# Attention's last product as three rounded products, and new orders of issue, in a fused attention and feed-forward kernel

## What was changed

q's result of the exponential step stays in the buffer `eq`; VectorE writes its rounded part `qTh`, and GpSimd the rest, `qTl`. M is split by ScalarE (`Mh`, the old copy with a rounded type) and VectorE (`Ml`). `attend` makes six fp32r products where it made two float32 ones. In the head the constant products `keep_busy` are gone, the loads are issued in another order, and `lbT` and two bias rows lie in buffers that are used later. The orders of issue on all engines, and the lists of bank uses, are new.

```diff
-        qT = [sb(f"qT{c}", [P, S]) for c in range(NC)]
+        qTh, qTl = ([sb(f"{n}{c}", [P, S], F32R) for c in range(NC)] for n in ("qTh", "qTl"))
-        lbT = sb("lbT", [P, NL, NC, P])
-        M = sb("M", [P, NC, D])
+        Mh, Ml = (sb(n, [P, NC, D], F32R) for n in ("Mh", "Ml"))
+            def q_lower(i, h, m):
+                pool.wait_ge(q_high, nth(i, 2 * NC, h * NC + m))
+                pool.tensor_tensor(qTl[m][:, half(h)], eq[:, m, :], qTh[m][:, half(h)].bitcast(F32), ALU.subtract
+                                   ).then_inc(q_low[m], 1)
             def q_exp(i, h, m, at):
-                if h:
-                    act.wait_ge(q_ready, nth(i, 2 * NC, m))
+                if h or at != HEAD:
+                    act.wait_ge(q_low[m], i * 2 + h)
             def m_copy(i, at):
-                act.activation(M[:].rearrange("p c d -> p (c d)"), RB[r][:], ACT.Copy).then_inc(m_ready, 1)
+                act.activation(Mh[:].rearrange("p c d -> p (c d)"), RB[r][:], ACT.Copy).then_inc(m_high, 1)
             def q_elu(i, h, m, at):
-                dve.scalar_tensor_tensor(qT[m][:, half(h)], eq[:, m, :], 1.0, RB[r][:], ALU.min, ALU.max
+                dve.scalar_tensor_tensor(eq[:, m, :], eq[:, m, :], 1.0, RB[r][:], ALU.min, ALU.max
                                          ).then_inc(q_ready, 1)
+            def q_higher(i, h, m):
+                dve.wait_ge(q_ready, nth(i, 2 * NC, h * NC + m))
+                dve.tensor_scalar(qTh[m][:, half(h)], eq[:, m, :], 1.0, 0.0, ALU.mult, ALU.add).then_inc(q_high, 1)
+            def m_lower(i, at):
+                dve.wait_ge(m_high, nth(i, 1, 0))
+                dve.tensor_tensor(Ml[:].rearrange("p c d -> p (c d)"), RB[r][:],
+                                  Mh[:].rearrange("p c d -> p (c d)").bitcast(F32), ALU.subtract).then_inc(m_ready, 1)
...
             def attend(i, p, at):
-                pe.wait_ge(q_ready, nth(i, 2 * NC, p // 2 * NC + NC - 1))
+                for m in range(NC):
+                    pe.wait_ge(q_low[m], nth(i, 2, p // 2))
                 pe.wait_ge(m_ready, nth(i, 1, 0))
+                pairs = [(q, w, c) for q, w in ((qTl, Mh), (qTh, Ml), (qTh, Mh)) for c in range(NC)]
                 for t in range(2):
-                    for c in range(NC):
-                        ins = pe.matmul(RB[r][:, t * D:(t + 1) * D], qT[c][:, (2 * p + t) * P:(2 * p + t + 1) * P],
-                                        M[:, c, :], start=(c == 0), stop=(c == NC - 1))
+                    for n, (q, w, c) in enumerate(pairs):
+                        ins = pe.matmul(RB[r][:, t * D:(t + 1) * D], q[c][:, (2 * p + t) * P:(2 * p + t + 1) * P],
+                                        w[:, c, :], start=(n == 0), stop=(n == len(pairs) - 1))
                 ins.then_inc(rot_full[r], 1)
...
-            def keep_busy():
-                pe.wait_ge(consts, CONSTS)
-                for n in range(4):
-                    pe.matmul(FB[1][1][:, n * P:(n + 1) * P], ident[:], mean_w[:], start=True, stop=True)
             def head():
                 lb_transpose()
-                keep_busy()
-                keep_busy()
                 vec_transpose()
-                keep_busy()
-                keep_busy()
+                bias_mean()
                 weight_transpose(0)
...
```

More of the change, by code:

```diff
@@ L189, in block_kernel @@
         BD = sb("BD", [P, NC * P])
-        M = sb("M", [P, NC, D])
+        Mh, Ml = (sb(n, [P, NC, D], F32R) for n in ("Mh", "Ml"))
         Y = sb("Y", [P, 2, 2, D])
+        lbT = [RES[:, HT + l, :].rearrange("p (c n) -> p c n", c=NC) for l in range(4)] + [
+            BD[:].rearrange("p (c n) -> p c n", c=NC), G[:, 0, :].rearrange("p (c n) -> p c n", c=NC)]
         la = Y[:].rearrange("p a t d -> p (a t) d")[:, 0:NBLK, :]
-        b_qk, b_v = G[0:2].rearrange("p c d -> p (c d)"), M[0:1, 0, :]
+        b_qk, b_v = eq[0:2, 0, :], Y[0:1, 1, 1, :]
         bank = [ctx.enter_context(nc.psum_tensor(f"bank{n}", [P, BANK], F32)) for n in range(8)]
@@ L239, in block_kernel @@
                 "guess_sq_ready", "guess_off_ready", "rk_ready", "kh_ready", "g_done", "g_copied"))
-        eq_ready, q_ready, bd_ready, m_ready = (
-            sem(n) for n in ("eq_ready", "q_ready", "bd_ready", "m_ready"))
+        eq_ready, q_ready, q_high, bd_ready, m_high, m_ready = (
+            sem(n) for n in ("eq_ready", "q_ready", "q_high", "bd_ready", "m_high", "m_ready"))
+        q_low = [sem(f"q_low{m}") for m in range(NC)]
         y_ready, ln2_stats, ln2_mean, ln2_var, ln2_rstd, z_ready, res_ready = (
@@ L323, in head @@
                 load_codes(0)
+                load_projection(0, Wq, w_q)
+                load_x(0, 1)
+                load_projection(1, Wk, w_k)
                 load_projection(2, Wv, w_v)
-                load_projection(1, Wk, w_k)
+                load_row(bo_r, bo.unsqueeze(0))
                 load_codes(1)
-                load_projection(0, Wq, w_q)
+                load_codes(2)
                 load_out()
-                load_x(0, 1)
-                load_row(bo_r, bo.unsqueeze(0))
-                load_codes(2)
                 load_row(gamma_r, gamma.unsqueeze(0))
@@ L451, in head @@
                 dequantise(1)
+                ln1_root(0, 1)
                 dequantise(2)
                 dequantise(3)
-                ln1_root(0, 1)
                 dequantise(4)
+                dequantise(5)
                 qk_lower(0)
                 qk_lower(1)
-                base_xn(0, 0, HEAD)
                 add_squares(0, 0, 0)
                 add_squares(0, 1, 0)
+                base_xn(0, 0, HEAD)
                 ffn_root(0, 0, 0)
                 ffn_root(0, 1, 0)
[L463 to L466, removed]
                 base_xn(0, 1, HEAD)
                 base_xn(0, 2, HEAD)
+                base_xn(0, 3, HEAD)
+                g_lower(pool, 0, 0, 0, 0)
+                g_lower(pool, 0, 0, 0, 1)
+                g_lower(pool, 0, 1, 0, 0)
                 h_lower(pool, 0, 0, 0, 0)
+                q_lower(0, 0, 0)
                 h_lower(pool, 0, 0, 0, 1)
+                add_squares(0, 0, 1)
+                q_lower(0, 0, 1)
                 h_lower(pool, 0, 1, 0, 0)
                 h_lower(pool, 0, 1, 0, 1)
-                add_squares(0, 0, 1)
+                ffn_root(0, 0, 1)
                 add_squares(0, 1, 1)
-                ffn_root(0, 0, 1)
-                base_xn(0, 3, HEAD)
+                q_lower(0, 1, 0)
                 ffn_root(0, 1, 1)
-                ln1_root(1, 0)
                 g_lower(pool, 0, 0, 1, 1)
@@ L485, in head @@
                 ffn_root(0, 0, 2)
+                q_lower(0, 1, 1)
+                add_squares(0, 1, 2)
                 ln1_root(1, 1)
-                add_squares(0, 1, 2)
-                ln2_root(0, 1)
                 ffn_root(0, 1, 2)
@@ L498, in body @@
                 add_squares(i, 0, 0)
+                base_xn(i, 0, BODY)
                 ffn_root(i, 0, 0)
-                base_xn(i, 0, BODY)
                 base_xn(i, 1, BODY)
+                base_xn(i, 2, BODY)
                 add_squares(i, 1, 0)
-                base_xn(i, 2, BODY)
+                base_xn(i, 3, BODY)
                 ffn_root(i, 1, 0)
@@ L507, in body @@
                 g_lower(pool, i, 1, 0, 0)
+                h_lower(pool, i, 0, 0, 1)
                 h_lower(pool, i, 0, 0, 0)
-                h_lower(pool, i, 0, 0, 1)
+                h_lower(pool, i, 1, 0, 1)
                 h_lower(pool, i, 1, 0, 0)
-                h_lower(pool, i, 1, 0, 1)
                 add_squares(i, 0, 1)
+                q_lower(i, 0, 0)
+                ffn_root(i, 0, 1)
                 add_squares(i, 1, 1)
-                ffn_root(i, 0, 1)
-                base_xn(i, 3, BODY)
+                q_lower(i, 0, 1)
                 ffn_root(i, 1, 1)
+                ln1_root(i + 1, 0)
+                q_lower(i, 1, 0)
                 g_lower(pool, i, 0, 1, 1)
-                ln1_root(i + 1, 0)
                 g_lower(pool, i, 1, 1, 0)
@@ L522, in body @@
                 add_squares(i, 0, 2)
+                q_lower(i, 1, 1)
                 ln2_root(i, 0)
                 ffn_root(i, 0, 2)
+                add_squares(i, 1, 2)
                 ln1_root(i + 1, 1)
-                add_squares(i, 1, 2)
+                ln2_root(i, 1)
                 ffn_root(i, 1, 2)
+                g_lower(pool, i, 0, 2, 0)
                 g_lower(pool, i, 0, 2, 1)
-                g_lower(pool, i, 0, 2, 0)
-                ln2_root(i, 1)
+                g_lower(pool, i, 1, 2, 0)
                 g_lower(pool, i, 1, 2, 1)
-                g_lower(pool, i, 1, 2, 0)
                 ln2_root(i, 2)
@@ L538, in tail @@
                 base_xn(i, 0, TAIL)
+                base_xn(i, 1, TAIL)
                 ffn_root(i, 0, 0)
-                base_xn(i, 1, TAIL)
+                add_squares(i, 1, 0)
                 base_xn(i, 2, TAIL)
-                add_squares(i, 1, 0)
+                base_xn(i, 3, TAIL)
```

(178 more changed lines are left out.)

180 lines of the change are left out of this document (88 added, 92 removed), and 19 rows, old and new, of tables (BODY_USES, HEAD_USES, TAIL_USES).

## What the kernel has to compute

```python
xn  = layernorm(x)
# attention, 16 heads of 16
q   = elu(heads(xn @ Wq + bq)) + 1
k   = elu(heads(xn @ Wk + bk)) + 1;  k = k / sqrt(sum(k*k) + 1e-6)
att = (q @ k.T) @ heads(xn @ Wv + bv)          # no softmax
att = layernorm(xn + merge(att) @ Wo + bo) * gamma + beta
# feed-forward, three blocks of two linear layers
h = xn
for j in range(3):                             # w = dequantised 4-bit codes, plus lora_b @ lora_a
    h = h + linear(gelu(layernorm(linear(h, 2*j))), 2*j + 1)
out = x + att + h
```

## Baseline

| | before |
|---|---|
| time, median of 3 | 617.35 us (617.32 to 617.86) |
| profiled execution, its own time | 618.35 us |
| its span | 616.5 us |
| TensorE matmul (PE) busy | 589.8 us, 96% |
| VectorE (DVE) busy | 522.0 us, 85% |
| ScalarE (ACT) busy | 403.9 us, 66% |
| GpSimd (POOL) busy | 374.9 us, 61% |
| granted TensorE clock, mean | 0.997 of full speed |
| chain of waits that ended last, TensorE's share | 71% |

### One profiled run, no edit

The page is one execution under the profiler, slowest core; times in us unless marked ns, Lnnn a source line. Parts: engine busy times, 40 slices in busy tenths (PEclk is TensorE's granted clock), DMA queues, the critical chain, the costliest instruction groups (busy, mean ns, idle before and its releaser), DMA issues.

```text
span 616.5 us, 10218 instructions
## 1 busy us (share of the span) xinstructions
PE 589.8 (96%) x3285; PEld 497.9 (81%) x3285; DVE 522.0 (85%) x1164; ACT 403.9 (66%) x619; POOL 374.9 (61%) x361
## 2 busy tenths in 40 slices
PE   4999999999999999999999999999999999999985
PEld 4787889788897879878797788978899687987875
DVE  2779889798888989898897988979798888989697
ACT  2777656839767577766768487674877667685641
POOL 5556655765655766557557566557575576566644
PEclk9999999999999999999999999999999999999998
DMA  8003001500022000500004000230004000020001
GB/s 275 28 2 132 6 2 43 162 2 0 1 109 97 0 0 25 163 16 0 0 34 170 0 0 0 82 123 0 0 0 176 28 0 0 34 102 1 1 1 70
DMA packets 11461, 29.02 MB, mean 47 GB/s; under 512 B 2592, under 2 KB 4272, under 8 KB 11440
## 3 DMA queue, kind: packets, MB, share of 16 engines
q1 hardware_dynamic: 10960, 28.35, 13.4%
q10 hardware_dynamic: 480, 0.41, 0.2%
HBM read 20.37 MB, written 8.39 MB: 47 GB/s over the span
## 4 chain that ended last, share of the span: by engine, by line
PE 71%; issue 9%; POOL 8%; DVE 6%; ACT 4%; DMA 1%; POOLq 0%; SPq 0%; DVEq 0%; ACTq 0%
PE bank L1478 19%; PE bank L1484 9%; PE bank L1605 8%; PE bank L1594 7%; PE bank L1649 6%; PE bank L1616 4%; PE bank L1551 4%; POOL gl L262 3%; PE bank L1570 3%; PE bank L1561 2%; PE bank L1578 2%; PE bank L1538 2%; PE bank L1471 2%; ACT L630 1%; POOL hTl L267 1%
## 5 line engine op out<-in xcount | busy, mean ns | idle before, releaser
L262 POOL TENSOR_TENSOR gl<-fw,gh 128x512 fp32r<-128x512 f32 x80 | 103.4, 1308 | 48.7 <-ACT gh L635 30.0
L620 ACT ACTIVATE fw<-bank,b1c 128x512 f32<-128x512 f32 x96 | 62.2, 685 | 61.8 <-PE bank L1484 61.8
L417 POOL TENSOR_TENSOR sqs<-fw 128x512 f32<-128x512 f32 x48 | 63.5, 1324 | 56.3 <-ACT fw L620 56.3
L923 DVE SCALAR_TENSOR_TENSOR fw<-bank,b1c,rb 128x512 f32<-128x512 f32 x96 | 67.8, 746 | 22.3 <-ACT rb L626 22.2
L267 POOL TENSOR_TENSOR hTl<-hT,hTh 128x512 fp32r<-128x512 f32 x40 | 53.6, 1355 | 48.9 <-ACT hTh L639 34.4
L630 ACT ACTIVATE fw<-fw,vec 128x512 f32<-128x512 f32 x96 | 74.1, 809 | 4.3 <-DVE fw L923 3.8
L392 POOL TENSOR_TENSOR rsf<-vef,neghalf 128x4 f32<-128x4 f32 x48 | 50.0, 1042 | 42.7 <-DVE vef L914 42.0
L1605 PE MATMUL bank<-K,XN 128*128 128x256 f32 x256 | 61.7, 384 | 0.0
L1649 PE MATMUL bank<-M,qT 128*128 128x256 f32 x256 | 60.0, 382 | 0.0
L392 POOL TENSOR_TENSOR rs<-ve,neghalf 128x2 f32<-128x2 f32 (+1 forms) x48 | 40.3, 840 | 31.6 <-DVE ve L1020 20.7
L626 ACT ACTIVATE rb<-bank 128x512 f32<-128x512 f32 x48 | 28.4, 591 | 38.6 <-PE bank L1578 38.6
(11 more groups left out here) (157 smaller groups left out, 1589.6 us busy)
## 6 DMA issues: line engine op xcount, KB each, us to landing
X<-in_L_attn_x_dram SPq DMA_DIRECT2D x16, 512.0 KB, 6.1
RES<-in_L_attn_x_dram SPq DMA_DIRECT2D x16, 512.0 KB, 4.3
out_dram<-RES SPq DMA_DIRECT2D x14, 512.0 KB, 2.8
XNB<-in_L_ffn_qweights_dram SPq DMA_DIRECT2D x2, 512.0 KB, 7.8
out_dram<-RES SPq DMA_DIRECT2D x4, 256.0 KB, 2.1
RES<-in_L_ffn_qweights_dram SPq DMA_DIRECT2D x1, 512.0 KB, 8.8
Y<-in_L_ffn_lora_a_dram ACTq DMA_DIRECT2D x4, 96.0 KB, 5.7
Wp<-in_L_attn_Wv_dram SPq DMA_DIRECT2D x1, 256.0 KB, 8.2
```

The source lines that it names most:

```text
L262: engine.tensor_tensor(gl[:, h, m, :], fw[:, h, m, :], gh[:, h, m, :].bitcast(F32), ALU.subtract).then_inc(g_low[h][m], 1)
L417: pool.tensor_tensor(sqs[:, h, :], fw[:, h, 0, :], fw[:, h, 1, :], ALU.add).then_inc(sqs_ready[h], 1)
L620: act.activation(fw[:, h, m, :], FB[h][m][:], ACT.Square, bias=b1c[:, m, j:j + 1]).then_inc(sq_ready[h], 1)
L923: dve.scalar_tensor_tensor(fw[:, h, m, :], FB[h][m][:], b1c[:, m, j:j + 1], rb[:, h, :], ALU.add, ALU.mult).then_inc(yn_ready[h], 1)
```

## A guess before measuring

The prediction took TensorE to bound the kernel: 617.35 - 9.3 (shorter attends) - 1 (constant products) + 1.5 (waits) = 608.5 us, with a range of 604.5 to 613.0.

## On the chip

Change in run time: -1.2%.

The changed kernel takes 610.65 us (median of 4, 609.91 to 611.00) against 617.61 us before: a ratio of 0.9882, 95% interval 0.9870 to 0.9895. It is faster by 7.0 us. The profiled execution took 611.00 us, its span is 609.3 us, and the granted TensorE clock was 0.999.

The account below looks back on a forecast made before the run.

Parts of the forecast that it names:

- TensorE bounds the kernel: Loop body: TensorE busy 73.76 of 75.00 us, so time it is spared comes off, if others keep it fed.
- What one attend saves: In attend: 12 fp32r products take 1.44 us against 1.73, saving 0.29 us each, 9.3 us over 32 attends.
- What comes back in waits: Feed-forward chain and M: VectorE's added operations may delay steps, M is ready 0.7 us later; 1.5 us taken back.
- The constant products: In the head: they occupied 5.7 us, amid waits for loads and the weight chain; 1 us counted as gain.
- The way to a slower kernel: Between TensorE's steps: VectorE's added 2.5 us a sample stands in full, about 628 us; chance of slower 0.07.

## Review

### Why the time came out so

The change made the kernel faster by 7.0 us, 617.6 to 610.65, in two parts of about the same size: with attend put back to its float32 form inside the changed kernel the time was 614.4 us, so about 3.4 us come from the new orders (the head has 0.1 us of it in the trace), and 3.7 us from the shorter products. Inside the changed kernel the shorter products spare TensorE 8.7 us (attend takes 46.8 us and not 55.5), and 4.8 us of that came back as waits for a chain of other engines, which the longer products had covered.

**That TensorE bounds the kernel, so that what it is spared comes off the time**, was the prediction's base, and it is only half true. This is the step that failed. In the 75 us of a loop body TensorE was busy for 73.76 us, but the 1.24 us of waits were not left-overs: attend stood beside a chain of other engines, and a shorter attend only uncovers that chain. In the changed kernel the place looks like this. TensorE, ScalarE and GpSimd from the last low products (L1531) of a half of the feed-forward to `turn_squares` (L1617), TensorE's step that takes in the summed squares; attend is L1698:

```profile
294.41 1.10 PE L1531 MATMUL bank<-hTl,WTh 128*128 128x512 f32 x4
...
295.35 0.40 PE L1698 MATMUL bank<-Mh,qTl 128*128 128x256 f32 x2
...
295.51 1.24 ACT L640 ACTIVATE fw<-bank,b1c 128x512 f32<-128x512 f32 x2
...
296.75 0.60 PE L1518 MATMUL bank<-ident,XN 128*128 128x128 f32 x4
296.84 1.27 POOL L419 TENSOR_TENSOR sqs<-fw 128x512 f32<-128x512 f32 x1 [3.03 <-ACT fw L640]
...
298.16 0.66 PE L1617 MATMUL bank<-ident,sqs 128*128 128x128 f32 x4 [0.81 <-POOL sqs L419]
```

The squares take ScalarE 1.24 us and their sum takes GpSimd 1.27, one after the other, so `turn_squares` starts 298.16 - 295.35 = 2.81 us after attend does. The twelve products of one attend and a transposition last 2.0 us, and TensorE waits for 0.81. With attend in its float32 form in the same kernel:

```profile
296.60 1.89 PE L1697 MATMUL bank<-Mh,qTh 128*128 128x256 f32 x8
298.33 0.60 PE L1518 MATMUL bank<-ident,XN 128*128 128x128 f32 x4
299.42 0.65 PE L1617 MATMUL bank<-ident,sqs 128*128 128x128 f32 x4 [0.49 <-POOL sqs L419]
```

The distance is 299.42 - 296.60 = 2.82 us, the same. In a loop body, shortening the first of the four attends brings nothing. The old kernel shows the same place with a wait of 0.19 us:

```profile
297.71 1.99 PE L1649 MATMUL bank<-M,qT 128*128 128x256 f32 x8
...
300.33 0.66 PE L1570 MATMUL bank<-ident,sqs 128*128 128x128 f32 x4 [0.19 <-POOL sqs L417]
```

It and the old kernel with only the products shortened agree in the same way: 2.62 us from attend to `turn_squares` in both, with attend at 1.83 and 1.51 us. So not all of the growth from 0.19 to 0.81 us is the products' doing: in the new orders, with attend still in its float32 form, the wait is 0.49 us already. There ScalarE starts the squares 0.2 us later, 0.17 us after attend starts (296.77 against 296.60) where in the old order it starts 0.05 us before it (297.66 against 297.71); without the splitting this stretch is 2.82 us too, so it is the order and not the added work.

A second such place stands at the last attend of a sample, where `spread_rstd`, which takes in the root of the squares' sum, waits for GpSimd to compute it: there the old kernel didn't wait, and with only the products shortened it waits for 0.65 us in a loop body:

```profile
308.77 0.62 PE L1578 MATMUL bank<-ident,rsf 128*128 128x128 f32 x4 [0.65 <-POOL rsf L392]
```

That the uncovered chain is the cause, and not the added work, was shown three ways. The shorter products alone, in the old kernel and with no work added, spared TensorE 7.0 us in attend, its waits grew by 7.1 us, and the kernel was only 2.5 us faster. Without all the roundings and subtractions the changed kernel took 610.1 us, as with them. And 0.47 us of extra products in each loop body of the changed kernel cost 0.11 us beside that chain and 0.46 us in a stretch without waits.

**What one attend saves**, 0.29 us by the rows of k's projection, 9.3 us in 32, was exact as TensorE's time: attend took 56.0 us before and 46.8 after. As kernel time it was mis-sized: 3.7 us in the new orders, 2.5 in the old ones. The Trainium skill, "FP8 and Floating Point Precision", section "TensorE Precision Notes", gives true float32 four passes through the array. The trace comes near that: 8 recorded float32 matmuls, 4 products, took 1.73 us, 0.43 each, about 3.7 times the 0.117 us from one fp32r product of that size to the next.

**What comes back in waits**, 1.5 us in the prediction for VectorE's added steps and the later M, measured 5.4 us after the head's first products, and for another reason. With attend in its float32 form in the changed kernel, with every added step in place, they were 0.6 us more than in the old kernel; the shorter products brought the other 4.8. The added steps themselves were harmless. I had counted 2.5 us a sample on VectorE and the chip took 3.2 (25.3 us in all), since the rounding of q took 617 ns in the mean and not 446. With all the splitting left out the changed kernel was only 0.5 us faster (610.1 us), which the intervals don't tell from nothing.

**The constant products**, counted as 1 us of gain, were worth nothing: without them alone the old kernel took 618.55 us against 617.72. The changed head as a whole took 101.65 us against 102.07, and its first data came 0.9 us earlier.

**The new orders** were given no gain at all in the sum, and brought about 3.4 us together with the new head: 1.9 us in the loop bodies, 1.7 in the tail, 0.1 in the head, by the traces. One thing that they did can be read in the rows. In the old order one `k_hat`, VectorE's step that scales K, ran in every loop body beside GpSimd's sum of the squares and took 1.79 us for 0.68; the product that reads K (L1605) starts 0.06 us after it ends:

```profile
350.04 1.29 POOL L417 TENSOR_TENSOR sqs<-fw 128x512 f32<-128x512 f32 x1
350.08 1.79 DVE L982 TENSOR_TENSOR K<-K,rk 128x512 f32<-128x512 f32 x1
...
351.93 0.92 PE L1605 MATMUL bank<-K,XN 128*128 128x256 f32 x3
```

In the new one none takes over 1.02 us, and the group's busy time fell by 9.5 us, which is part of why VectorE's busy time rose by only 7.9 us, though 25.3 us were added. The first matmul of that product starts 0.32 us before the next one and not 0.22, and no such gap is left in the new orders, so the rows put about 0.1 us on this hold, of the 0.3 us that the new orders brought in each loop body. Where the rest comes from was not tested.

**The way to a slower kernel** that the prediction named, VectorE's added steps in the chain in full, about 628 us, did not happen: without them the changed kernel took 610.1 us, so they are off that chain.

The number forecast, 608.5 us, came near to the 610.65 measured because two errors met, which was luck. The products with the waits behind them were forecast at 7.8 us of gain and brought 3.7; the head and the orders were forecast at 1 us and brought 3.4.

### What to carry to other kernels

A busy share of 98% doesn't say that an engine's time counts everywhere. Before crediting a shorter instruction, look at what its engine waits for next: if the instruction stands between the last input of a chain of other engines and the step that waits for that chain, its time is filler, and shortening it alone returns nothing (0 of 0.33 us at the first attend of a loop body here). The cheap test is to add a known time at that place and the same time elsewhere; the two costs tell which stretches are bound by the engine.

### What the runs showed of the hardware

- **TensorE started at about half pace, and the granted clock doesn't show it.** In the old kernel's head without constant products, groups took 1.91 us for 1.03 us, while the rows by stretch (window, length, TensorE's busy time and count, granted clock, DMA share, GB/s) show the granted clock at 1.00, its upper level of 2.4 GHz:

```profile
12.00:16.00 4.00, 3.92 (x15) 1.00 1.05 376
16.00:20.00 4.00, 4.00 (x10) 1.00 0.12 40
```

  With the constants, 16 of them took 3.62 us, the next 16 took 2.09, and what followed ran at full pace. The loads don't explain the slow start: the DMA share was 1.07 from 10.00 to 12.50 us, in the slow sixteen, and 1.06 from 12.50 to 14.70 us, in the faster ones. The Trainium skill, "TensorE: Matmul & The Clock Gate", section "What's actually happening", has the engine begin at 1.2 GHz and rise once it is busy. The durations agree with that rule; the granted clock of the profile doesn't show it. The constants bought the pace and paid for it with their own time: the two heads reach the first feed-forward product within 0.32 us of each other.

- **An instruction of VectorE with SBUF operands alone can be held by GpSimd.** The rounding of q took 421 ns in the median and up to 1,136 (line, shapes, and min/median/max in ns):

```profile
L1015 DVE TENSOR_SCALAR qTh<-eq x32: 414/421/1136, 47.9 to 584.1; 128x512 fp32r<-128x512 f32 x32
```

  All ten that took over 800 ns began while a TENSOR_TENSOR of 512 columns ran on GpSimd and ended about 0.3 us after it (the longest after the first of two). The `k_hat` above fits too: it began 0.04 us after GpSimd's sum and ended 0.54 us after it. The Trainium skill, "VectorE: DVE Perf Modes", section "Two Vector instructions with no wait between them", speaks of a second SBUF read interface of VectorE that it shares with GpSimd. The rows fit one side being held by the other, but no run separates that path from other causes.
